# Pacing GpSimd's last row scatters by TensorE's steps, and moving the expert contributions behind them

## The chip, the cores and the metric

One core of one Trainium2 chip runs the whole program. The metric is the device time of one execution in microseconds (us). The median of three runs of the kernel before stands beside one execution that was profiled.

## The reference, cut to what matters

8192 rows of 128 float32 values pass through two layers. Layer 0 is cross attention with 16 heads and a dense mixture of six small experts. Layer 1 is cross attention with one head and a mixture of eight larger experts, of which each row uses two. Only the last block bears on the change:

```python
logits = x @ Wg
top_vals, top_idx = jax.lax.top_k(logits, 2)
probs = jax.nn.softmax(top_vals, axis=-1)
for e in range(8):
    u, v = x @ W1[e], x @ W2[e]
    y = (u * sigmoid(u) * v) @ W3[e]
    out = out + y * weights[..., e][..., None]
```

The kernel computes it sparsely: each row goes to its two experts alone.

## The kernel before, in words

**The stages.** The first stage (to about 320 us) is layer 0's attention. The second is a software pipeline over 16 groups of 512 rows, the fused loop over `STEPS` (19 rounds): layer 0's mixture, layer 1's attention, and the routing of layer 1's mixture. The third is the sparse stage, `sparse(t)` on each engine, which takes 142 tiles of 128 routed rows, one tile of one expert after the other. Its first 17 steps are written out by hand between the leftovers of groups 14 and 15 (their attention, statistics, routing).

**How a row reaches its expert.** GpSimd (POOL in the profile) sends each routed row to a table in HBM, `dispatch.rows` (`sorted_rows` in the trace), sorted by expert. `scatter(n, which)` issues for group n eight indirect DMAs of 128 rows (L1113; four for the first expert of each row, four for the second). The table has two halves, groups 0 to 7 and 8 to 15, and 71 tiles are planned for each half. Group 13, 14 and 15's scatters belong to the second half. The send buffers are double (`send[n % 2]`): ScalarE's `routed_rows(n)` writes them and waits in `group_sent(act, n - 2)` until the scatters of group n - 2 have landed; `number_rows(n)` on GpSimd waits for the same.

**A step of the sparse stage.** SyncE (SP) loads a tile's rows from the table into one of seven buffers (L1071; from tile 68 on it first waits for the scatters of groups 14 and 15). In step t TensorE multiplies tile t - 2 with its expert's first weights (L1748, eight records), transposes tile t (L1758), multiplies tile t - 4 with the second weights (L1767, four records in the trace) and raises `ends_mm`. VectorE (DVE) copies the transposed tile (L1293), multiplies gate and value, and writes the weighted result of tile t - 4 into `shares[(t - 4) % 32]` (L1309), raising `share_ready`; from tile 32 on, it first waits, once in four tiles, until the contributions that last used these buffers have landed (`kept`). ScalarE (ACT) applies the activation (L1517) and copies the next weights (L1524).

**Contributions.** For each tile GpSimd issues one indirect DMA (L1121) that writes the 128 rows of a share to `contributions` in HBM, at twice the row's number plus its choice. In the fused code's last rounds on GpSimd, i = 19, 20 and 21, the deviations of groups 14 and 15 (L258, L262), the scatters of groups 13, 14 and 15 and the contributions of tiles 0 to 3 and 4 to 11 stand in turn; tiles 12 to 141 follow. Each contribution waits for `share_ready` alone.

**The end.** From step 104 on SyncE loads pairs of contributions of groups 0 to 7 (L1041), and VectorE adds them in steps 108 to 139 (L1330). Groups 8 to 15 wait until all 142 contributions have landed (`blocks_kept(sp, BLOCKS)`); then SyncE loads them, VectorE adds (L1336, L1338) and ScalarE stores (L1028).

A wait on GpSimd is this pair:

```python
def wait_alone(eng, semaphore, value):
    eng.wait_ge(semaphore, value)
    eng.nop(nofuse=True)
```

Of the kernel before, what the change touches and what calls it, by code (L numbers as in the profile page):

```python
# [18 lines left out]
G = TILES // GT  # L19
# [14 lines left out]
DTILES = HALVES * HALF_TILES  # L34
# [27 lines left out]
# [4 lines that stand above are left out]
# [686 lines left out]
def within(n):  # L752
    return 0 <= n < G
# [161 lines left out]
def mixtures_and_attention(nc, sb, psum, sem, c, a, X, dispatch, out):  # L915
# [28 lines left out]
    ln2 = LayerNorm("r", sb, sem, c, X, own_rows=False)  # L944
# [38 lines left out]
    STEPS = range(G + 3)  # L983

    KH = HID1 // P
    HIDDEN, OUT = 2, 4
    KEEP = 32
# [8 lines left out]
    shares = [c.v_heads[i // (KEEP // 2)][:].rearrange("p g u s -> p (g u s)")[:, i % (KEEP // 2) * D:i % (KEEP // 2) * D + D]  # L996
              for i in range(KEEP)]
    token = sb("d_token", [P, KEEP], U32)
# [11 lines left out]
    hidden_mm, ends_mm, silu_done, h_ready, share_ready = (sem(f"d_{n}") for n in ("hidden_mm", "ends_mm", "silu_done", "h_ready", "share"))  # L1010
    kept = [sem(f"d_kept{i}") for i in range(8)]
    pair_loaded = [sem(f"d_pair_loaded{i}") for i in range(4)]
    added, stored = sem("d_added"), sem("d_stored")
    PAIRS_AT, ADDS_AT = 104, 108
    BLOCKS = -(-DTILES // 4)

    def blocks_kept(eng, blocks):

        for i in range(8):
            tiles = sum(min(4, DTILES - 4 * b) for b in range(i, blocks, 8))  # L1020
            eng.wait_ge(kept[i], 16 * tiles)  # L1021
# [9 lines left out]
    def group_sent(eng, n):  # L1031

        eng.wait_ge(dispatch.sent[n % 2], 16 * 2 * GT * (n // 2 + 1))

    with nc.Block() as block:
        @block.sync
        def _(sp):
            def load_pair(g):
                if g >= 4:
                    group_added(sp, g - 4)  # L1040
                sp.dma_start(both[g % 4], dispatch.contributions[bass.ts(g, 2 * GW), :].rearrange("(p t k) d -> p t k d", t=GT, k=2)  # L1041
                             ).then_inc(pair_loaded[g % 4], 16)
# [11 lines left out]
            for t in range(0, DTILES, 4):  # L1054
# [20 lines left out]
                if PAIRS_AT <= t < PAIRS_AT + 4 * GH:  # L1075
                    load_pair((t - PAIRS_AT) // 4)
            blocks_kept(sp, BLOCKS)
            for g in range(GH, G):
# [4 lines left out]
        @block.gpsimd  # L1083
        def _(pool):
            def spread_deviation(ln, n):
                if within(n):
                    ln.deviation(pool, n)
                    ln.offset(pool, n)

            def deviation1(n):  # L1090
                if within(n):
                    ln1.deviation(pool, n)

            def number_rows(n):

                if within(n):
                    if n >= 2:
                        group_sent(pool, n - 2)
                    for k in range(2):
                        last = pool.tensor_copy(send[n % 2][k][:, :, D], dispatch.places[:, k, bass.ts(n, GT)])  # L1100
                    last.then_inc(numbered, 1)

            def scatter(n, which):
                if within(n):
                    if which[0] == 0:
                        pool.wait_ge(numbered, n + 1)
                        pool.wait_ge(top1.op_done, top1.ops * (n + 1))
                        wait_alone(pool, place_step, PLACE_STEPS * (n + 1))
                    if which[0] == GT:
                        wait_alone(pool, second_row_ready, n + 1)  # L1110
                    for i in which:
                        k, j = i // GT, i % GT
                        pool.indirect_dma_start(dispatch.rows, bass.IndirectOffsetOnAxis(ap=slots[n % 2][:, k, j:j + 1], axis=0),  # L1113
                                                send[n % 2][k][:, j, :], None).then_inc(dispatch.sent[n % 2], 16)

            def keep_shares(b):

                tiles = range(4 * b, min(4 * b + 4, DTILES))
                for t in tiles:
                    wait_alone(pool, share_ready, t + 1)  # L1120
                    pool.indirect_dma_start(dispatch.contributions, bass.IndirectOffsetOnAxis(ap=token[:, t % KEEP:t % KEEP + 1], axis=0),  # L1121
                                            shares[t % KEEP], None).then_inc(kept[b % 8], 16)

            pool.memset(chosen[:].rearrange("p t e -> p (t e)"), 0.0).then_inc(set_up, 1)
            for i in range(G + 6):
                spread_deviation(ln2, i - 5)
                if i == G + 4:
                    keep_shares(0)
                if i == G + 5:
                    keep_shares(1)  # L1130
                    keep_shares(2)
                scatter(i - 6, (0, 1))
                deviation1(i - 3)
                scatter(i - 6, (2, 3))
                spread_deviation(ln, i + 1)
                scatter(i - 6, (4,))
                number_rows(i - 5)
                scatter(i - 6, (5, 6, 7))
            for b in range(3, BLOCKS):
                keep_shares(b)  # L1140
            blocks_kept(pool, BLOCKS)

        @block.vector
# [678 lines left out]
def build(nc, a, out):  # L1822
    with ExitStack() as ctx:
        def sb(name, shape, dt):
            return ctx.enter_context(nc.sbuf_tensor(name, shape, dt))

        def sem(name):
            return ctx.enter_context(nc.semaphore(name))

        X = sb("X", [P, TILES, D], F32)  # L1830
        c = Shared()
        dispatch = Dispatch(nc, sb, sem)
        load_constants(nc, sb, sem, c, a, dispatch)
        c.ln = LayerNorm("b", sb, sem, c, X)
        for phase, args in ((attention_of_layer0, (c, a, X, dispatch)), (mixtures_and_attention, (c, a, X, dispatch, out))):

            with ExitStack() as own:
                phase(nc, lambda n, s, d: own.enter_context(nc.sbuf_tensor(n, s, d)),
                      lambda n, s, d: own.enter_context(nc.psum_tensor(n, s, d)),
                      lambda n: own.enter_context(nc.semaphore(n)), *args)  # L1840
# [62 lines left out]
```

## Time and profile before

| what | us |
|---|---|
| median of three runs | 856.21 |
| lowest and highest of them | 850.5 and 856.99 |
| the profiled execution, its own time | 854.69 |
| the span of its trace | 852.9 |

The trace begins with the first instruction and ends with the last; 1.8 us of the profiled execution lie around it. All times below count from the start of the span. Busy time over the span: TensorE 781.3 us (92%), VectorE 721.7 (85%), ScalarE 575.0 (67%), GpSimd 473.8 (56%). These shares mix three stages with different limits, so each stretch is read by itself. "issue" as the end of an idle time means that the profile shows nothing that the engine waited for.

### The profile page before, as it was taken

The numbers are of one execution on the slowest core, as the hardware profiler recorded it, in microseconds if no ns is written. First come the engines' busy times: TensorE is split into PE (matmuls) and PEld (weight loads), VectorE is DVE, ScalarE is ACT, GpSimd is POOL, SyncE is SP. The second block draws the span as 40 slices with busy tenths as digits, with TensorE's granted clock in tenths as the row PEclk, the third lists the DMA queues.
The fourth block names the chain that finished last, engine by engine and source line by source line (L and its number), as shares of the span: only waits on it lengthen the run. The fifth ranks groups of instructions, "written<-read, shape, count | busy, mean of one in ns | idle before, by whom it ended". The sixth has DMA issues, their size and how long they took to land. (4 is left out here: it accounts for less than half of the span.)

```text
span 852.9 us, 26325 instructions
## 1 busy us (share of the span) xinstructions
PE 781.3 (92%) x8408; PEld 602.9 (71%) x8408; DVE 721.7 (85%) x3041; ACT 575.0 (67%) x1209; POOL 473.8 (56%) x504
## 2 busy tenths in 40 slices
PE   4999999999999987999999999988899999999960
PEld 2566666666666654677677766766789999999960
DVE  3789898888989886898999999987689888889965
ACT  2777777777877755588887888754656666666630
POOL 3445544445544501215677667757567777777770
PEclk9999999999999997999998999988899999999985
DMA  9100010000000002001111111113223443346738
GB/s 246 50 24 25 22 42 22 22 22 22 22 24 19 3 2 63 1 20 34 38 55 42 45 38 52 48 38 96 58 64 97 112 114 98 99 125 194 233 94 296
DMA packets 62211, 57.95 MB, mean 68 GB/s; under 512 B 10320, under 2 KB 52099, under 8 KB 62115
## 3 DMA queue, kind: packets, MB, share of 16 engines
q1 hardware_dynamic: 44547, 34.25, 14.9%
q0 software_dynamic: 8640, 17.84, 6.1%
q10 hardware_dynamic: 8928, 4.70, 1.9%
q8 instruction: 45, 0.74, 0.4%
q14 instruction: 51, 0.42, 0.2%
HBM read 32.74 MB, written 24.02 MB: 67 GB/s over the span
## 5 line engine op out<-in xcount | busy, mean ns | idle before, releaser
L1121 POOL DMA_INDIRECT contributions<-v_heads,d_token x142 | 142.3, 1002 | 45.2 <-issue 29.7
L1113 POOL DMA_INDIRECT sorted_rows<-r_send,r_slots x128 | 127.7, 998 | 50.3 <-issue 33.5
L1748 PE MATMUL bc_bank<-d_xT,d_w 128*128 128x128 f32 x1136 | 152.5, 278 | 0.1
L1748 PEld LDWEIGHTS bc_bank<-d_xT,d_w 128*128 128x128 f32 x1136 | 140.2, 194 | 0.6 <-issue 0.4
L1517 ACT ACTIVATE b_hidden<-bc_bank 128x256 f32<-128x256 f32 x142 | 54.6, 384 | 78.4 <-PE bc_bank L1748 76.3
L493 POOL TENSOR_SCALAR a_k_heads<-a_kT,first 128x512 f32<-128x512 f32 x60 | 93.3, 1573 | 0.8 <-ACT a_kT L546 0.8
L1524 ACT COPY d_w<-w 128x512 f32 x142 | 86.9, 612 | 2.5 <-issue 0.5
L570 ACT ACTIVATE a_probs<-a_scores 128x1024 f32<-128x1024 f32 x64 | 65.6, 1025 | 30.4 <-PE a_scores L672 30.3
L411 DVE TENSOR_REDUCE a_neg_max<-a_scores 128x16 f32<-128x1024 f32 x64 | 78.1, 1220 | 9.3 <-PE a_scores L662 7.9
L577 ACT COPY a_probsT<-a_probsT_bank 128x512 f32<-128x512 f32 x128 | 74.8, 584 | 13.3 <-PE a_probsT_bank L689 12.8
L689 PE MATMUL a_probsT_bank<-first,a_probs 128*128 128x128 f32 x512 | 79.7, 278 | 2.2 <-ACT a_probsT L577 0.3
L408 DVE TENSOR_REDUCE a_denom<-a_probs 128x16 f32<-128x1024 f32 x64 | 77.4, 1209 | 1.7 <-issue 1.3
L662 PE MATMUL a_scores<-a_k_heads,a_qT 32*64 32x256 f32 x1024 | 71.7, 395 | 3.0 <-issue 2.8
L484 POOL TENSOR_TENSOR X<-X,out_bias 128x512 f32 (+1 forms) x16 | 20.3, 1271 | 89.2 <-ACT a_xn L533 86.5
L689 PEld LDWEIGHTS a_probsT_bank<-first,a_probs 128*128 128x128 f32 x512 | 57.6, 141 | 12.4 <-issue 5.8
L1293 DVE COPY d_xT<-bc_bank 128x128 f32<-128x128 f32 x142 | 41.1, 290 | 26.8 <-PE bc_bank L1767 23.9
L1593 PE MATMUL bc_bank<-b_xnT,w 128*128 128x512 f32 x96 | 55.9, 699 | 0.0
L1309 DVE TENSOR_SCALAR v_heads<-bc_bank,d_ends 128x128 f32<-128x128 f32 x142 | 48.9, 344 | 0.5 <-PE bc_bank L1767 0.5
L1644 PE MATMUL bc_bank<-w,b_weighted 128*128 128x128 f32 x384 | 48.3, 284 | 0.0
L662 PEld LDWEIGHTS a_scores<-a_k_heads,a_qT 32*64 32x64 f32 x1024 | 33.5, 133 | 19.9 <-issue 10.3
L1644 PEld LDWEIGHTS bc_bank<-w,b_weighted 128*128 128x128 f32 x384 | 45.3, 196 | 1.9 <-issue 0.6
L1767 PE MATMUL bc_bank<-w_in,b_hidden 128*128 128x128 f32 x288 | 45.0, 280 | 0.5 <-DVE v_heads L1309 0.5
(215 smaller groups left out, 1904.1 us busy)
## 6 DMA issues: line engine op xcount, KB each, us to landing
d_rows<-sorted_rows SPq DMA_DIRECT2D x142, 65.0 KB
X<-in_x SPq DMA_DIRECT2D x16, 256.0 KB, 3.1
b_hidden<-contributions SPq DMA_DIRECT2D x8, 512.0 KB, 4.5
b_weighted<-contributions SPq DMA_DIRECT2D x8, 512.0 KB, 4.9
out_x<-X ACTq DMA_DIRECT2D x16, 256.0 KB
ctxT<-in_ctx_T SPq DMA_DIRECT2D x16, 192.0 KB, 3.0
c_ctxT<-in_ctx_T SPq DMA_DIRECT2D x16, 192.0 KB, 2.4
contributions<-v_heads,d_token POOLq DMA_INDIRECT x142
```

The source lines that it names most:

```text
L408: dve.reduce_sum(denom[:], probs[u % 2][:].rearrange("p (h k) -> p h k", k=S), AX_X).then_inc(sum_done, 1)
L411: dve.tensor_reduce(neg_max[:], scores[u % 2][:].rearrange("p a (h k) -> p (a h) k", k=S), AX_X, ALU.max, negate=True).then_inc(max_done, 1)
L493: last = pool.tensor_scalar(keys_of_head(par, j), kT[:], c.head_of_group[:, j:j + 1], None, ALU.mult)
L570: act.activation(probs[(u + 1) % 2][:], scores[(u + 1) % 2][:].rearrange("p a n -> p (a n)"), ACT.Exp, scale=SCALE0).then_inc(exp_done, 1)
L577: act.copy(probsT[u % 2][:, half * HU // 2:(half + 1) * HU // 2, :].rearrange("p u q -> p (u q)"), probsT_bank[:]).then_inc(pT_ev, 1)
L662: last = pe.matmul(scores[u % 2][S * b:S * b + S, s, bass.ts(h, 4 * S)], qT[par][rows_in, h, tile, :], k_heads[par][rows_in, tile, h].rear ...
L689: last = pe.transpose(probsT_bank[:, bass.ts(k, P)], probs[u % 2][:, bass.ts(half * HU // 2 + k, P)], c.ident[:])
L1113: pool.indirect_dma_start(dispatch.rows, bass.IndirectOffsetOnAxis(ap=slots[n % 2][:, k, j:j + 1], axis=0), send[n % 2][k][:, j, :], None) ...
L1121: pool.indirect_dma_start(dispatch.contributions, bass.IndirectOffsetOnAxis(ap=token[:, t % KEEP:t % KEEP + 1], axis=0), shares[t % KEEP], ...
L1524: act.copy(w12[t % 3][:], c.w12[:, bass.ds(experts[t % 4], 1)].rearrange("d a i h -> d (a i h)")).then_inc(w12_ready, 1)
L1644: last = pe.matmul(y[:, bass.ts(j, P)], weighted[n % 2][:, k, bass.ts(j, P)], c.w2_0[:, k, :], start=(k == 0), stop=(k == C0 - 1))
L1748: last = pe.matmul(uv[m % 2][:, bass.ts(i, P)], w12[m % 3][:, bass.ts(i, P)], xT[m % 4][:], start=True, stop=True)
```

## The change

GpSimd's program past the fused loop is written out anew; nothing else changes. The loop now runs 19 rounds instead of 22. Behind it the scatters of groups 13, 14 and 15 each wait, through `after_step`, for the end of one further TensorE step: steps 0 to 7, 8 to 15 and 16 to 23. `number_rows(14)` stands ahead of group 13's scatters, and the deviation of group 15 between their sixth and seventh. All 142 contributions stand behind the last scatter. Contribution t waits for its share as before, and also for the end of TensorE's step t + 5 + max(0, 19 - t // 6): step 24 for tile 0, step 29 for tiles 5 and 6, six tiles in five steps from there on, and step t + 5 from tile 114 on.

```diff
+    BEHIND, CATCH_UP = 19, 6
...
-            def keep_shares(b):
-
-                tiles = range(4 * b, min(4 * b + 4, DTILES))
-                for t in tiles:
-                    wait_alone(pool, share_ready, t + 1)
-                    pool.indirect_dma_start(dispatch.contributions, bass.IndirectOffsetOnAxis(ap=token[:, t % KEEP:t % KEEP + 1], axis=0),
-                                            shares[t % KEEP], None).then_inc(kept[b % 8], 16)
+            def after_step(step):
+
+                wait_alone(pool, ends_mm, min(step, DTILES + OUT - 1) + 1)
+
+            def scatter_paced(n, pieces, step):
+                for i in pieces:
+                    after_step(step + i - pieces[0])
+                    scatter(n, (i,))
+
+            def keep_share(t):
+
+                wait_alone(pool, share_ready, t + 1)
+                after_step(t + OUT + 1 + max(0, BEHIND - t // CATCH_UP))
+                pool.indirect_dma_start(dispatch.contributions, bass.IndirectOffsetOnAxis(ap=token[:, t % KEEP:t % KEEP + 1], axis=0),
+                                        shares[t % KEEP], None).then_inc(kept[t // 4 % 8], 16)
...
-            for i in range(G + 6):
+            for i in STEPS:
                 spread_deviation(ln2, i - 5)
-                if i == G + 4:
-                    keep_shares(0)
-                if i == G + 5:
-                    keep_shares(1)
-                    keep_shares(2)
...
-            for b in range(3, BLOCKS):
-                keep_shares(b)
+            spread_deviation(ln2, 14)
+            number_rows(14)
+            scatter_paced(13, range(0, 6), 0)
+            spread_deviation(ln2, 15)
+            scatter_paced(13, range(6, 8), 6)
+            scatter_paced(14, range(0, 8), 8)
+            number_rows(15)
+            scatter_paced(15, range(0, 8), 16)
+            for t in range(DTILES):
+                keep_share(t)
```

The first place is GpSimd's program around group 15's deviation (`r_rstd`, `r_minus_mean`; the rows `sorted_rows<-r_send1` are group 13's scatters). Before:

```order
L1113 DMA sorted_rows<-r_send1_0,r_slots1 69376x130 [waits r_place_step,r_numbered,r_op_done]
L1113 DMA sorted_rows<-r_send1_0,r_slots1 69376x130 x3
L1113 DMA sorted_rows<-r_send1_1,r_slots1 69376x130 [waits r_second_row]
L1100 COPY r_send0_0<-places 128x4 [waits sent0]
L1100 COPY r_send0_1<-places 128x4
L1113 DMA sorted_rows<-r_send1_1,r_slots1 69376x130 x3
L258 TENSOR_TENSOR r_rstd<-r_variance,minus_half 128x4 [waits r_stats_done]
L262 TENSOR_TENSOR r_minus_mean<-r_negated,r_rstd 128x4 [waits r_rstd_done]
L1121 DMA contributions<-v_heads0,d_token 20224x128 [waits d_share] x4
```

All eight scatters of group 13 stand ahead of the deviation there. After:

```order
L1101 COPY r_send0_0<-places 128x4 [waits sent0]
L1101 COPY r_send0_1<-places 128x4
L1114 DMA sorted_rows<-r_send1_0,r_slots1 69376x130 [waits d_ends_mm,r_place_step,r_numbered,r_op_done]
L1114 DMA sorted_rows<-r_send1_0,r_slots1 69376x130 [waits d_ends_mm] x3
L1114 DMA sorted_rows<-r_send1_1,r_slots1 69376x130 [waits d_ends_mm,r_second_row]
L1114 DMA sorted_rows<-r_send1_1,r_slots1 69376x130 [waits d_ends_mm]
L258 TENSOR_TENSOR r_rstd<-r_variance,minus_half 128x4 [waits r_stats_done]
L262 TENSOR_TENSOR r_minus_mean<-r_negated,r_rstd 128x4 [waits r_rstd_done]
L1114 DMA sorted_rows<-r_send1_1,r_slots1 69376x130 [waits d_ends_mm] x2
```

The last two scatters of group 13 have moved behind the deviation of group 15, and the contributions are gone from here.

The second place is what follows on GpSimd: the scatters of group 14 (`r_send0`) and 15 (`r_send1`) and the contributions. Before:

```order
L1121 DMA contributions<-v_heads0,d_token 20224x128 [waits d_share] x4
L1113 DMA sorted_rows<-r_send0_0,r_slots0 69376x130 [waits r_place_step,r_numbered,r_op_done]
L1113 DMA sorted_rows<-r_send0_0,r_slots0 69376x130 x3
L1113 DMA sorted_rows<-r_send0_1,r_slots0 69376x130 [waits r_second_row]
L1100 COPY r_send1_0<-places 128x4 [waits sent1]
L1100 COPY r_send1_1<-places 128x4
L1113 DMA sorted_rows<-r_send0_1,r_slots0 69376x130 x3
L1121 DMA contributions<-v_heads0,d_token 20224x128 [waits d_share] x8
L1113 DMA sorted_rows<-r_send1_0,r_slots1 69376x130 [waits r_place_step,r_numbered,r_op_done]
L1113 DMA sorted_rows<-r_send1_0,r_slots1 69376x130 x3
L1113 DMA sorted_rows<-r_send1_1,r_slots1 69376x130 [waits r_second_row]
```

Twelve contributions stand ahead of or between these scatters. After, with the first 16 contributions:

```order
L1114 DMA sorted_rows<-r_send0_0,r_slots0 69376x130 [waits d_ends_mm,r_place_step,r_numbered,r_op_done]
L1114 DMA sorted_rows<-r_send0_0,r_slots0 69376x130 [waits d_ends_mm] x3
L1114 DMA sorted_rows<-r_send0_1,r_slots0 69376x130 [waits d_ends_mm,r_second_row]
L1114 DMA sorted_rows<-r_send0_1,r_slots0 69376x130 [waits d_ends_mm] x3
L1101 COPY r_send1_0<-places 128x4 [waits sent1]
L1101 COPY r_send1_1<-places 128x4
L1114 DMA sorted_rows<-r_send1_0,r_slots1 69376x130 [waits d_ends_mm,r_place_step,r_numbered,r_op_done]
L1114 DMA sorted_rows<-r_send1_0,r_slots1 69376x130 [waits d_ends_mm] x3
L1114 DMA sorted_rows<-r_send1_1,r_slots1 69376x130 [waits d_ends_mm,r_second_row]
L1114 DMA sorted_rows<-r_send1_1,r_slots1 69376x130 [waits d_ends_mm] x3
L1130 DMA contributions<-v_heads0,d_token 20224x128 [waits d_share,d_ends_mm] x16
```

The same 16 scatters come first, each with a wait of its own for a step, and every contribution comes later.

## Rows read from the trace of the kernel before

**Rows 1.** Chain that ended last: start us, us, what.

```profile
829.89 2.23 DMA contributions<-v_heads,d_token
...
832.31 3.53 DMA b_hidden<-contributions
...
848.46 0.69 DVE X L1338
```

**Rows 2.** Timeline of GpSimd: start us, us, instruction, idle time before it.

```profile
611.40 0.99 POOL L1113 DMA_INDIRECT sorted_rows<-r_send,r_slots  x1 [0.15 <-issue]
...
621.76 0.20 POOL L262 TENSOR_TENSOR r_minus_mean<-r_negated,r_rstd 128x4 f32<-128x4 f32 x1
622.49 1.03 POOL L1121 DMA_INDIRECT contributions<-v_heads,d_token  x1 [0.54 <-DVE v_heads L1309]
...
628.09 0.96 POOL L1121 DMA_INDIRECT contributions<-v_heads,d_token  x1 [0.30 <-issue]
629.36 0.96 POOL L1113 DMA_INDIRECT sorted_rows<-r_send,r_slots  x1 [0.30 <-issue]
630.62 0.96 POOL L1113 DMA_INDIRECT sorted_rows<-r_send,r_slots  x1 [0.30 <-issue]
...
660.99 0.96 POOL L1121 DMA_INDIRECT contributions<-v_heads,d_token  x1 [0.30 <-issue]
...
782.26 1.08 POOL L1121 DMA_INDIRECT contributions<-v_heads,d_token  x1 [0.30 <-DVE v_heads L1309]
...
821.00 0.98 POOL L1121 DMA_INDIRECT contributions<-v_heads,d_token  x1 [0.30 <-DVE v_heads L1309]
...
829.89 0.96 POOL L1121 DMA_INDIRECT contributions<-v_heads,d_token  x1 [0.30 <-issue]
```

**Rows 3.** Timeline of VectorE: the last share, tile 141.

```profile
825.55 0.35 DVE L1309 TENSOR_SCALAR v_heads<-bc_bank,d_ends 128x128 f32<-128x128 f32 x1 [0.54 <-PE bc_bank L1767]
```

**Rows 4.** Windows: busy us (x count) of PE, PEld, DVE, ACT, POOL; clock; DMA.

```profile
622.00:626.00 4.00, 4.00 (x23) 4.00 (x23) 2.14 (x11) 1.64 (x4) 1.49 (x2) 0.57 0.19 50
...
680.00:700.00 20.00, 20.00 (x182) 20.00 (x180) 16.50 (x74) 12.91 (x28) 15.34 (x16) 1.00 0.44 120
...
780.00:800.00 20.00, 20.00 (x181) 20.00 (x180) 20.00 (x88) 12.81 (x28) 15.73 (x15) 1.00 0.78 221
```

**Rows 5.** Timeline of TensorE: ends of steps 7, 8, 9, 24, 29, 141 and 145.

```profile
621.64 0.30 PE L1758 MATMUL bc_bank<-first,d_rows 128*128 128x128 f32 x1 [1.95 <-DVE d_xT L1293]
621.78 0.77 PE L1767 MATMUL bc_bank<-w_in,b_weighted 128*128 128x128 f32 x4
622.35 1.92 PE L1748 MATMUL bc_bank<-d_xT,d_w 128*128 128x128 f32 x8
...
624.27 1.06 PE L1767 MATMUL bc_bank<-w_in,b_hidden 128*128 128x128 f32 x4
...
626.37 0.61 PE L1767 MATMUL bc_bank<-w_in,b_hidden 128*128 128x128 f32 x4
626.96 0.66 PE L1686 MATMUL bc_pair<-first,r_send 128*128 128x128 f32 x4
...
650.29 0.61 PE L1767 MATMUL bc_bank<-w_in,b_hidden 128*128 128x128 f32 x4
...
658.33 0.61 PE L1767 MATMUL bc_bank<-w_in,b_hidden 128*128 128x128 f32 x4
...
820.63 0.61 PE L1767 MATMUL bc_bank<-w_in,b_hidden 128*128 128x128 f32 x4
...
824.83 0.68 PE L1767 MATMUL bc_bank<-w_in,b_hidden 128*128 128x128 f32 x4 [0.46 <-DVE v_heads L1309]
```

**Rows 6.** One line's waits on GpSimd's queue (L65), 630.7 to 639.3 us.

```profile
L65 POOLq EVENT_SEMAPHORE  x8: 17/17/17, 630.8 to 639.0; - x8
```

**Rows 7.** Timeline of ScalarE around routed rows of group 15.

```profile
624.74 0.62 ACT L1524 COPY d_w<-w 128x512 f32 x1
625.26 1.64 ACT L274 ACTIVATE r_send<-X,r_minus_mean,r_rstd 128x128 f32<-128x128 f32 x4
```

## The prediction

> **What bounds the kernel now.** I read the chain of waits from its end first. It runs back from the last add on VectorE through the loads of contributions to the landing of the last contribution: issued on GpSimd at 829.89, landed 2.23 us later, first load at 832.31 [rows 1]. Nothing of groups 8 to 15 can be added before, so everything behind the last issue, 852.9 - 829.89 = 23.0 us, hangs on that one instruction.
>
> The timelines of GpSimd and VectorE say why it was issued so late. Its share was ready at 825.55 + 0.35 = 825.90 [rows 3], 4.0 us earlier. GpSimd was behind: from 660.99 (tile 12, the thirteenth L1121) to 829.89 (tile 141) it issues 130 contributions with never more than 0.31 us between two [rows 2]. The 0.30 us is no wait for data, since scatters that wait for nothing have it too (630.62). So one issue costs 0.96 + 0.30 = 1.27 us in a row.
>
> The windows show the other engine that is full, TensorE: 20.00 of 20 us, at the full clock, granted 1.00 (2.4 GHz), from 680 to 700 [rows 4]. Counting transposes from step 0, step 29 ends at 658.94 and step 141 at 821.24 [rows 5]: (821.24 - 658.94) / 112 = 1.449 us a step. TensorE sets the pace of the shares, GpSimd the time of the last contribution. GpSimd's 1.27 is shorter than a step, so it catches up: tile 12's share is made in step 16, about 8 x 1.449 ahead of the end of step 24 at 650.90 [rows 5], so it goes out some 21 us behind; tile 141 only 4.0. Between 782.26 and 821.00, where VectorE also adds (20.00 of 20 us at 780 to 800 [rows 4]), 27 issues take 38.74 us, 1.435 each [rows 2], about a step: there it catches up no more.
>
> So a later start of GpSimd's row of issues is not forgiven unless it falls below what catching up can mend, and 4.0 us are already unmended.
>
> **The change part by part.**
>
> *The contributions start later.* Before, GpSimd had issued 12 contributions among the scatters when it came to tile 12 at 660.99. After, tile 0 waits for step 24, which ends at 650.29 + 0.61 = 650.90, and the last paced scatter, after step 23, is out just before. Tiles 0 to 5 go one to a step, so tile 5 follows step 29: 658.94 and about 0.28 for the wake-up (an estimate, a little under the 0.30 between issues), 659.2. From there the schedule allows six tiles in five steps, 5 x 1.449 = 7.25 us, and GpSimd needs 6 x 1.27 = 7.60: it can't keep the schedule, and works back to back from tile 6 on. Tile 12 comes at 659.2 + 7 x 1.266 = 668.1, against 660.99: **7.1 us later**. From tile 12 both kernels have the same 129 issues back to back with the same cost in the same places: those 7.1 us, some five or six issues, fall behind 821.00, at 1.27 like those there now. The schedule doesn't hold them: tile 113 is due after step 119, 789.4, and goes out at about 798 (before, tile 107 at 782.26 and six more at 1.435; then 7.1 on top). The share doesn't either: it is ready earlier still. So the last issue moves from 829.89 to 837.0. With the adds of groups 0 to 7 hidden under the steps as before, the 23.0 us behind it stay.
>
> *The second wait of a contribution*, and the wait of each paced scatter. Nearest row: the scatter at 629.36 has three waits and a no-operation where 630.62 has none, and both come 1.27 us after the issue ahead of them [rows 2]. The waits' own rows say why: the eight waits of tiles 4 to 11 ran at 630.8 to 639.0, 17 ns each, while their DMAs started at 639.83 and later [rows 6]. The queue of GpSimd passes its waits ahead of the DMAs, so they cost nothing while GpSimd is behind. The other end is a DMA behind a vector operation: 0.54 us with a wait, at 622.49, and 0.15 without, at 611.40 [rows 2], so 0.39 for a wait, times 136 contributions 53 us. That one stands behind an empty queue. I take 0, by the nearest row; a wait can't make an issue shorter, so nothing lies below.
>
> *Group 13's last two scatters behind the deviation of group 15.* Queued behind them on GpSimd is nothing that TensorE needs soon, but ScalarE's routed rows of group 15 wait for all eight to land. The deviation ends as before at 621.76 + 0.20, and the sixth scatter, after step 5, is out long before. The seventh takes the place of the contribution at 622.49, the eighth follows at 622.49 + 1.03 + 0.30 = 623.8 (step 7 ended at 621.78 + 0.77 = 622.55 [rows 5]) and lands, by the 2.23 us of rows 1, at 626.1. ScalarE began these rows at 625.26, right behind a copy [rows 7]; now 0.8 us later. TensorE's transposes of them began at 626.96, when step 9 ended [rows 5]; the rows then end at 626.1 + 1.64 = 627.7, so TensorE stands **0.8 us**, and every later step and GpSimd's start with it. The lower end is 0, if the eighth lands 0.8 us faster; the upper 0.8 + 1.5, with the clock, as follows.
>
> *That clock.* Step 7 stood 1.95 us, and in 622 to 626 the granted clock was 0.57, mostly the lower level, 1.2 GHz [rows 4]; step 8 took from 622.35 to 625.33, 2.98 us instead of 1.449 [rows 5], so 1.5 more. The Trainium skill ("TensorE: Matmul & The Clock Gate", Part 1) says that the lower clock is the default and that activity alone releases it, which the trace bears out here; by this rule the new gap could bring another such stretch and the rise would be 9.4 us instead of 7.9. I take no drop, as the gap is under half of that one.
>
> *What costs nothing.* Scatters of groups 14 and 15: after steps 8 to 23, done by about 651, while before the last went out just ahead of 660.99; SyncE asks for them only at tile 68. `kept`: tile 3, issued after step 27 at about 656 (steps 24 to 29 take 1.61 each) and landed by 659, is needed at step 36, 658.94 + 7 x 1.449 = 669; 10 us of cover, and growing. The first half's loads need tile 71: 660.99 + 59 x 1.27 + 7.1 + 2.2 = 745, and are issued from step 104 - 7 on, at 658.94 + 68 x 1.449 = 757 or later.
>
> *Sum.* 7.1 + 0.8 = 7.9 us on the profiled execution's 854.69 (its span 852.9 and 1.8 around it): **862.6**. The median is 1.5 above that execution; from it the same rise gives 864.1.
>
> **The rivals.**
>
> *GpSimd keeps the schedule: not slower.* If the 0.30 us ahead of an issue were a wait, as the view has it for some (VectorE's `v_heads` at 782.26), an issue would cost 0.96, six 5.8, under five steps. The contributions would then end with TensorE: step 145 at 824.83 + 0.68 = 825.51 [rows 5], 0.28 and 0.8 for the stand, 826.6 instead of 829.89: 3.3 less, 851.4. Against it: the 0.30 before scatters that wait for nothing. It decides from an issue of under 1.21 us (7.25 / 6) on. Chance 0.10.
>
> *Waits that are not passed ahead.* With two waits, a pair of records of 17 ns might be paid on each of 136 contributions: 0.034 x 136 = 4.6 us on top, 867.2. For it: GpSimd is the engine that decides, so any price counts 136 times. Against it: three waits at 629.36 cost nothing. Chance 0.12; 0.03 more for a part of the 0.39.
>
> *The clock falls in the new gap*: 862.6 + 1.5 = 864.1. For it: the drop at 622; against it: shorter gap, busy steps around it. Chance 0.15.
>
> *The early steps run freer.* TensorE's gaps before 640 could shrink if scatters hindered them; but those gaps end on VectorE and ScalarE (the 1.95 by `d_xT`), not on a DMA. To gain over 1% it would have to mend 7.9 and 8.5 us more. Chance 0.03.
>
> **How the numbers follow.** The forecast, GpSimd late by 7.1 and TensorE by 0.8, has 0.57, with 860 to 865 as its own range. With the waits' 4.6 and the clock's 1.5 together 868.7, and with half of the rise mended and the runs' own spread of some 3 us, 856; 856 to 869 leaves out the first rival and the far end of the waits. About 1% (8.6 us) is what a measurement of this kernel tells from no change. The rise of 7.9 lies just under it: of the forecast's 0.57 I count 0.40 within and 0.17 slower. Within get also 0.08 of the first rival, 0.05 of the clock and 0.01: 0.54. Slower get 0.15 of the waits and 0.10 of the clock: 0.42. Faster keeps 0.04.
>
> **What would show it.** In the changed kernel's timeline of GpSimd tile 0 should stand at 651 to 652.5, tile 12 near 669, and no gap over 0.31 from tile 6 to 141; the last issue near 837.8 with the last share at 826.7; the chain should again run over that DMA with 23 us behind. ScalarE should wait for scatters ahead of group 15's rows, and TensorE stand about 0.8 us before its transposes. It is wrong if GpSimd waits for steps anywhere past tile 20, if an issue costs under 1.21 or over 1.30 us ahead of 780, or if the last contribution goes out within 2 us of its share.

## The result and the profile after

The changed kernel takes 864.67 us (median of 10 runs, 860.91 to 867.92), the kernel before beside it on the same chip 854.43 (10 runs, 849.99 to 856.99). The ratio is 1.0127, with a 95% interval from 1.0099 to 1.0156: slower by 10.8 us, with 8.5 to 13.3 in the interval. The two medians themselves stand 10.2 us apart. The profiled execution took 865.99 us, its span 864.2.

The chain that ended last in the changed kernel (start us, us, what):

```profile
838.46 0.30 issue
838.77 0.96 POOL contributions L1130
...
841.29 2.22 DMA contributions<-v_heads,d_token
...
844.55 6.10 DMA b_weighted<-contributions
```

It is the chain of [rows 1] again, over the same last DMA, issued at 841.29 instead of 829.89: 11.4 us later. Behind it stand 22.9 us, against 23.0 before, so the whole rise of the profiled run lies ahead of this one issue. The chain now runs through seven further issues of GpSimd, back to back (from 832.46 on).

VectorE's last share of the changed kernel:

```profile
829.40 0.35 DVE L1321 TENSOR_SCALAR v_heads<-bc_bank,d_ends 128x128 f32<-128x128 f32 x1 [0.54 <-PE bc_bank L1779]
```

It is ready at 829.75, so the last issue comes 11.5 us behind its share; before, 4.0 [rows 3]. TensorE and VectorE gave 3.85 us of the rise (825.55 to 829.40), GpSimd the other 7.55.

GpSimd's timeline of the changed kernel (the last two scatters of group 13, the last scatter, tiles 0, 5, 6 and 12, and the last issue):

```profile
625.22 1.03 POOL L1114 DMA_INDIRECT sorted_rows<-r_send,r_slots  x1 [0.55 <-issue]
626.55 0.96 POOL L1114 DMA_INDIRECT sorted_rows<-r_send,r_slots  x1 [0.30 <-issue]
...
654.05 0.96 POOL L1114 DMA_INDIRECT sorted_rows<-r_send,r_slots  x1 [0.49 <-issue]
655.49 0.96 POOL L1130 DMA_INDIRECT contributions<-v_heads,d_token  x1 [0.48 <-issue]
...
663.55 0.96 POOL L1130 DMA_INDIRECT contributions<-v_heads,d_token  x1 [0.49 <-issue]
664.81 0.96 POOL L1130 DMA_INDIRECT contributions<-v_heads,d_token  x1 [0.30 <-issue]
...
672.38 0.96 POOL L1130 DMA_INDIRECT contributions<-v_heads,d_token  x1 [0.30 <-issue]
...
841.29 0.96 POOL L1130 DMA_INDIRECT contributions<-v_heads,d_token  x1 [0.30 <-issue]
```

From the last scatter to tile 5 the idle time ahead of an issue is 0.48 and more: GpSimd waits for TensorE's steps. From tile 6 on it is 0.30 to 0.32, and stays so to the end: the schedule of six tiles in five steps is never the limit again. Tile 12 comes 11.39 us after its place in [rows 2].

TensorE's and ScalarE's timelines of the changed kernel (step 0's transpose, step 6's, the end of step 9, the transposes of group 15's routed rows, the end of step 29; then ScalarE's routed rows of group 15):

```profile
606.05 0.30 PE L1770 MATMUL bc_bank<-first,d_rows 128*128 128x128 f32 x1 [0.15 <-ACT values L1503]
...
620.81 0.27 PE L1770 MATMUL bc_bank<-first,d_rows 128*128 128x128 f32 x1
...
629.09 0.61 PE L1779 MATMUL bc_bank<-w_in,b_hidden 128*128 128x128 f32 x4
630.68 0.66 PE L1698 MATMUL bc_pair<-first,r_send 128*128 128x128 f32 x4 [0.98 <-ACT r_send L274]
...
662.18 0.61 PE L1779 MATMUL bc_bank<-w_in,b_hidden 128*128 128x128 f32 x4
```

```profile
628.98 1.65 ACT L274 ACTIVATE r_send<-X,r_minus_mean,r_rstd 128x128 f32<-128x128 f32 x4 [0.83 <-DMA sorted_rows<-r_send,r_slots]
```

ScalarE waits 0.83 us for group 13's scatters to land, and TensorE 0.98 us for ScalarE; in [rows 5, 7] neither waited.

Before, steps 0 and 6 had their transposes here:

```profile
603.37 0.30 PE L1758 MATMUL bc_bank<-first,d_rows 128*128 128x128 f32 x1 [0.15 <-ACT values L1491]
...
618.09 0.27 PE L1758 MATMUL bc_bank<-first,d_rows 128*128 128x128 f32 x1
```

Step 0 itself starts at 606.05, against 603.37. That is 2.7 us of the profiled rise in a part of the program that the change doesn't touch. The windows of the fused loop show where (columns as in [rows 4]); first the changed kernel:

```profile
475.00:488.00 13.00, 13.00 (x49) 9.96 (x47) 9.19 (x50) 6.80 (x14) 9.94 (x13) 0.50 0.19 58
```

then the kernel before:

```profile
475.00:488.00 13.00, 12.62 (x89) 9.87 (x86) 11.94 (x70) 10.34 (x22) 9.96 (x13) 0.87 0.15 48
```

The granted clock was 0.50, the lower level, through 13 us of it, and TensorE did 49 matmuls there instead of 89. Such a stretch stands in five of the nine profiles taken for this study, that of the kernel before with a second wait among them (471 to 484 us: 0.50, 49 matmuls), so the change alone doesn't bring it. How often either kernel falls into it, and why, one profile of each doesn't tell. Over the nine executions step 0's transpose starts between 597.01 and 606.05 us, with the same program ahead of it. So from here on the last issue is counted from step 6's transpose of the same execution: 829.89 - 618.09 = 211.80 before, 841.29 - 620.81 = 220.48 after, 8.7 us more. That lies within the interval of the timed difference, near its lower end; the 2 us between it and 10.8 stay open.

### The profile page after: what moved, and what is told of

Its sections match the earlier page's. It is cut to its first block and busy times, and to the rows that moved or that the text cites. A ratio compares the mean times of both kernels' runs of the same rounds, so it can differ in the third digit from the quotient of the medians.

```text
span 864.2 us, 26491 instructions
## 1 busy us (share of the span) xinstructions
PE 780.9 (90%) x8408; PEld 603.4 (70%) x8408; DVE 721.1 (83%) x3041; ACT 574.0 (66%) x1209; POOL 472.1 (55%) x504
## 5 line engine op out<-in xcount | busy, mean ns | idle before, releaser
L1605 PE MATMUL bc_bank<-b_xnT,w 128*128 128x512 f32 x96 | 53.0, 666 | 0.9 <-DVE b_weighted L1176 0.9
```

## The experiments

**Theory of the late start.** From group 15's deviation on, GpSimd has 158 DMAs to issue at 1.27 us each, and is hardly ever idle before. Every microsecond of idle time that the change puts there, and every issue that it moves into that stretch, is paid at the end. **Rivals:** the further waits have a price at each issue; pacing the scatters is itself the cost, whatever stands behind them.

### The second wait alone

```diff
 wait_alone(pool, share_ready, t + 1)
+wait_alone(pool, ends_mm, t + 1)
```

> The kernel before with a second wait ahead of each of the 142 contributions, for a step of TensorE that has long ended. Late start: 0, ratio 1.000, 1.27 us from issue to issue ahead of 780 us. Rival, the wait has a price: 0.034 us each make 4.8 us, ratio 1.006 and 1.30 us from issue to issue; 0.39 us each would make 53 us.

Measured: ratio 0.9978 (0.9953 to 1.0003). Three issues of its timeline and its last:

```profile
701.13 0.96 POOL L1122 DMA_INDIRECT contributions<-v_heads,d_token  x1 [0.30 <-PE bc_bank L1768]
702.39 0.96 POOL L1122 DMA_INDIRECT contributions<-v_heads,d_token  x1 [0.30 <-issue]
703.66 0.96 POOL L1122 DMA_INDIRECT contributions<-v_heads,d_token  x1 [0.30 <-DVE v_heads L1310]
...
829.92 0.96 POOL L1122 DMA_INDIRECT contributions<-v_heads,d_token  x1 [0.30 <-issue]
```

1.26 and 1.27 us from issue to issue, as in [rows 2]. A wait that is met has no price here; that rival falls. The last issue is 212.57 behind step 6's transpose (617.35), 0.8 more than before, though the timed runs show no rise. So one profiled execution can differ from another by about that much in this count, and a difference of that size says little.

### The scatters paced, the contributions at their old places

```diff
+for t in range(4):
+    keep_share(t)
 scatter_paced(14, range(0, 8), 8)
 number_rows(15)
+for t in range(4, 12):
+    keep_share(t)
 scatter_paced(15, range(0, 8), 16)
-for t in range(DTILES):
+for t in range(12, DTILES):
     keep_share(t)
```

with `after_step` taken out of `keep_share`.

> The changed kernel with its paced scatters, but the contributions of tiles 0 to 3 and 4 to 11 back ahead of the scatters of groups 14 and 15, and no step waits on contributions. Late start: GpSimd is never idle between group 15's deviation and the last issue, and the scatters' step waits are met before their turn; only the two scatters of group 13 that now stand behind the deviation are two more issues in that full stretch, 2 x 1.27 = 2.5 us later at the end; ratio 1.003. TensorE stands about 1 us ahead of its transposes of group 15 as in the changed kernel, which does not add, since GpSimd sets the end. Rival, pacing the scatters is itself the cost: most of the rise stays, ratio 1.008 or more.

Measured: ratio 1.0017 (0.9991 to 1.0042). GpSimd's timeline at tiles 0 and 141:

```profile
626.09 0.96 POOL L1129 DMA_INDIRECT contributions<-v_heads,d_token  x1 [0.30 <-issue]
...
831.90 0.96 POOL L1129 DMA_INDIRECT contributions<-v_heads,d_token  x1 [0.30 <-issue]
```

Step 6's transpose is at 619.05 there, so the last issue is 212.85 behind it: 1.05 more than before and not the 2.5 of the two issues that were counted, since GpSimd was idle 1.1 us less (table below). With work standing between them, the paced scatters of groups 14 and 15 find their steps already ended. Pacing alone is not the cost.

### The new order alone, without any step wait

```diff
-scatter_paced(13, ...)
+scatter(13, (0, 1, 2, 3))
...
-scatter_paced(14, range(0, 8), 8)
+scatter(14, (0, 1, 2, 3))
...
-scatter_paced(15, range(0, 8), 16)
+scatter(15, (0, 1, 2, 3))
+scatter(15, (4, 5, 6, 7))
```

with `after_step` taken out of `keep_share`, and group 13's scatters ahead of the deviation as before.

> The kernel before with all contributions behind the last scatter and no step waits anywhere: the new order alone. Late start: group 14's scatters run from 622.5 to 632.6, then GpSimd is idle until the places of group 15 are there at about 638.3; its scatters end at 648.7 and tile 12 goes out at about 664.0 instead of 660.99, 3.0 us later: ratio 1.0035. So of the changed kernel's rise about a third would be the order and the rest the step waits. Rival, the order alone is the whole cost: ratio 1.009 or more.

Measured: ratio 1.0062 (1.0034 to 1.0089). Group 15's first scatter, tiles 0, 12 and 141:

```profile
632.46 1.02 POOL L1114 DMA_INDIRECT sorted_rows<-r_send,r_slots  x1 [4.37 <-DVE r_slots L1211]
...
642.64 1.48 POOL L1129 DMA_INDIRECT contributions<-v_heads,d_token  x1 [0.31 <-DVE v_heads L1324]
...
658.64 0.96 POOL L1129 DMA_INDIRECT contributions<-v_heads,d_token  x1 [0.30 <-issue]
...
828.51 0.96 POOL L1129 DMA_INDIRECT contributions<-v_heads,d_token  x1 [0.30 <-issue]
```

GpSimd waits 4.37 us for group 15's places: the time that tiles 4 to 11 filled before. The last issue is 216.87 behind step 6's transpose (611.64), 5.1 more than before. That is over the 3.0 expected, but below the changed kernel. Tile 12 comes 4.1 us later by this count, 0.8 of it since the first 12 issues of contributions took 16.0 us (642.64 to 658.64) and not 15.2; the row from there to tile 141 took 169.87 us instead of 168.90. So the order alone makes more of the rise than the third that was expected: 5.1 of 8.7 us by the traces, about half by the two ratios.

### The contributions behind, but not paced

```diff
 wait_alone(pool, share_ready, t + 1)
-after_step(t + OUT + 1 + max(0, BEHIND - t // CATCH_UP))
```

> The changed kernel with the contributions behind the last scatter, but without their wait for a step. Theory of the late start: GpSimd issues back to back from the last scatter on, so tile 12 follows that scatter by 13 issues of 1.27 us, 16.5 us, instead of 18.3 in the changed kernel; the last issue comes 1.9 us earlier than there, and of its rise of about 8.6 us (1.0%, without the 2.7 us that its profiled run lost ahead of the sparse stage) 6.8 stay: ratio 1.008 to the kernel before. Rival, the second wait has a price: 4.6 us or more of the rise go, ratio 1.005 or less, and the distance between two issues past tile 12 falls below that of the changed kernel.

Measured: ratio 1.0094 (1.0068 to 1.0120). Tiles 0, 12 and 141:

```profile
652.92 0.96 POOL L1129 DMA_INDIRECT contributions<-v_heads,d_token  x1 [0.30 <-issue]
...
668.71 0.96 POOL L1129 DMA_INDIRECT contributions<-v_heads,d_token  x1 [0.30 <-DVE v_heads L1320]
...
837.59 0.96 POOL L1129 DMA_INDIRECT contributions<-v_heads,d_token  x1 [0.30 <-issue]
```

219.17 behind step 6's transpose (618.42), 1.3 less than the changed kernel, against 1.9 expected. From issue to issue it is 1.27 as there, so a step wait has no price at each issue. What these waits do cost comes by the first six, and it is small: 1.3 us by one trace of each kernel, and the two timed intervals overlap.

### A later start

```diff
-BEHIND, CATCH_UP = 19, 6
+BEHIND, CATCH_UP = 24, 6
```

> The changed kernel with the first contribution behind step 29 instead of 24 (BEHIND is 24). Late start: every contribution comes 5 steps of 1.449 us, 7.2 us, later than in the changed kernel, and the end with it: its rise of about 8.6 us grows to about 15.9, ratio 1.0185. Tile 3 goes out after step 32 and is needed at step 36, so no share buffer is waited for. Rival, a fixed price of the waits or of the scatters' pacing: the ratio stays at that of the changed kernel, 1.010 to 1.013.

Measured: ratio 1.0198 (1.0147 to 1.0249). Step 6's transpose, then tiles 0 and 141:

```profile
616.92 0.27 PE L1770 MATMUL bc_bank<-first,d_rows 128*128 128x128 f32 x1
```

```profile
659.40 0.96 POOL L1130 DMA_INDIRECT contributions<-v_heads,d_token  x1 [8.51 <-PE bc_bank L1779]
...
844.71 0.96 POOL L1130 DMA_INDIRECT contributions<-v_heads,d_token  x1 [0.30 <-issue]
```

The last issue is 227.78 behind that transpose, 7.3 more than the changed kernel for five steps of 1.449. GpSimd stands idle 8.51 us ahead of tile 0, and the end pays for it in full. This is the plainest evidence for the theory: a start moved by itself moves the end by as much.

### Group 13's scatters back ahead of the deviation

```diff
 spread_deviation(ln2, 14)
-number_rows(14)
-scatter_paced(13, range(0, 6), 0)
-spread_deviation(ln2, 15)
-scatter_paced(13, range(6, 8), 6)
+scatter(13, (0, 1, 2, 3))
+scatter(13, (4,))
+number_rows(14)
+scatter(13, (5, 6, 7))
+spread_deviation(ln2, 15)
```

> The changed kernel with group 13's eight scatters unpaced and ahead of group 15's deviation, as before; everything else as changed. Late start: ScalarE's routed rows of group 15 no longer wait for a landing and TensorE's transposes of them follow step 9 at once, so steps 10 and later, and with them every paced issue, come 1.0 to 1.1 us earlier; the rest of the rise, about 7.5 us, stays: ratio 1.009 against 1.010 to 1.013 of the changed kernel. Rival, the stall is no part of the end: ratio as in the changed kernel.

Measured: ratio 1.0075 (1.0046 to 1.0105). ScalarE's routed rows of group 15, TensorE's transposes of them, and the last issue:

```profile
624.10 1.65 ACT L274 ACTIVATE r_send<-X,r_minus_mean,r_rstd 128x128 f32<-128x128 f32 x4
```

```profile
625.80 0.66 PE L1699 MATMUL bc_pair<-first,r_send 128*128 128x128 f32 x4 [0.39 <-ACT r_send L274]
```

```profile
836.32 0.96 POOL L1130 DMA_INDIRECT contributions<-v_heads,d_token  x1 [0.30 <-issue]
```

ScalarE no longer waits for a landing. TensorE still stands 0.39 us in this execution, 0.6 less than in the changed kernel. The last issue is 219.79 behind step 6's transpose (616.53): 0.7 less than the changed kernel, where 1.0 to 1.1 was expected. The two timed intervals overlap, and 0.7 us is no more than the 0.8 that the kernel with a second wait showed without a rise in time. That TensorE's stall goes is shown; that the end comes earlier by it isn't.

### Two contributions in GpSimd's idle time: an attempt to beat both

Before, GpSimd waits 5.65 us for group 15's statistics, between 614.9 and 620.6. Two shares are ready before it ends (tile 0's at 614.4, tile 1's at 617.2).

```diff
+if i == G + 4:
+    keep_shares(0, 0, 2)
 spread_deviation(ln2, i - 5)
 if i == G + 4:
-    keep_shares(0)
+    keep_shares(0, 2, 4)
```

> The kernel before with the contributions of tiles 0 and 1 ahead of group 15's deviation, in the 5.65 us in which GpSimd waits for VectorE's statistics. Late start: two issues of 1.27 us leave the stretch in which GpSimd is never idle, so the last issue comes 2.5 us earlier, at about 827.4, and up to 3.7 if the pause of 2.0 us ahead of tile 1 falls into that wait as well; the last share at 825.9 allows no more. Ratio 0.996 to 0.997. Rival, the end hangs on TensorE's steps alone: ratio 1.000.

Measured: ratio 1.0001 (0.9979 to 1.0022), no gain. GpSimd's timeline, at tiles 0 and 1 and group 15's deviation, and around 806 us:

```profile
615.32 0.96 POOL L1121 DMA_INDIRECT contributions<-v_heads,d_token  x1 [1.90 <-DVE v_heads L1311]
620.25 0.97 POOL L1121 DMA_INDIRECT contributions<-v_heads,d_token  x1 [3.98 <-DVE r_variance L254]
621.25 1.05 POOL L258 TENSOR_TENSOR r_rstd<-r_variance,minus_half 128x4 f32<-128x4 f32 x1
...
805.62 0.96 POOL L1121 DMA_INDIRECT contributions<-v_heads,d_token  x1 [0.56 <-issue]
809.32 1.30 POOL L1121 DMA_INDIRECT contributions<-v_heads,d_token  x1 [2.74 <-DVE v_heads L1311]
810.92 1.16 POOL L1121 DMA_INDIRECT contributions<-v_heads,d_token  x1 [0.30 <-DVE v_heads L1311]
...
831.11 0.95 POOL L1121 DMA_INDIRECT contributions<-v_heads,d_token  x1 [0.30 <-issue]
```

Tile 1's issue came only at 620.25 and put the deviation off: it starts 1.13 us behind its statistics (ready at 620.12), before 0.15. So not all of that time was idle. Still tile 12 went out at 656.61, 4.4 us ahead of [rows 2], and from about 770 on GpSimd kept up with the shares: nearly every issue stands 0.75 or 0.76 us behind its share, with mostly 0.3 to 0.6 us of idle time ahead of it. Then one gap of 2.74 us put it back where the kernel before is, and in the stretch of the adds it doesn't catch up. The share that the issue at 809.32 writes was there earlier:

```profile
806.06 0.34 DVE L1311 TENSOR_SCALAR v_heads<-bc_bank,d_ends 128x128 f32<-128x128 f32 x1
```

So the gap is not VectorE's, though the view names it; it is taken up under the last heading. The aim itself was too high, too. In the kernel before the last five shares (tiles 137 to 141) are ready between 822.23 and 825.90, 3.7 us, where four distances between issues are 5.1 us. A GpSimd only 0.75 us behind tile 137's share would issue tile 141 at 822.23 + 0.75 + 4 x 1.27 = 828.1, an estimate from these rows: of the 4.0 us at the end some 1.8 are to be had, and not the 2.5 to 3.7 that were expected. No version tried here beats the kernel before.

### The account

The idle time is what the gaps in GpSimd's timeline have over 0.31 us each, summed from the end of group 15's deviation to the last issue; N is the number of DMAs in that stretch; "last" is the last issue counted from step 6's transpose.

| kernel | N | idle us | last us | against before | ratio |
|---|---|---|---|---|---|
| before | 158 | 1.9 | 211.8 | | |
| second wait | 158 | 2.1 | 212.6 | +0.8 | 0.9978 |
| paced, old places | 160 | 0.8 | 212.9 | +1.1 | 1.0017 |
| two early | 156 | 7.7 | 213.3 | +1.5 | 1.0001 |
| order alone | 158 | 6.2 | 216.9 | +5.1 | 1.0062 |
| behind, not paced | 160 | 7.0 | 219.2 | +7.4 | 1.0094 |
| group 13 ahead | 158 | 10.6 | 219.8 | +8.0 | 1.0075 |
| changed | 160 | 8.8 | 220.5 | +8.7 | 1.0127 |
| later start | 160 | 15.9 | 227.8 | +16.0 | 1.0198 |

For the changed kernel, two more issues of 1.27 and 6.9 us more of idle time are 9.4 us, against 8.7 found. For the later start they are 2.5 and 14.0, 16.5 against 16.0. The issues' own mean duration moves by under 0.02 us, 3 us over the row, and takes up the rest. The scatters' step waits, the order and the wait of contributions are three ways to the same idle time, so their parts don't add: the order alone 5.1, with the scatters paced and group 13's last two behind the deviation 7.4, with the contributions paced as well 8.7. With one trace of each kernel, steps of about 1 us between these rows can't be told from chance; the later start's 7.3 us can, and so can the gap between the paced scatters at their old places and every version with the contributions behind them.

## Why the prediction was right, and where it was off

The forecast of 862.6 us has a range from 856 to 869, and the 864.67 measured lies in it, and in the forecast's own 860 to 865. The rise itself was put too low: 7.9 us lies just under the timed interval of 8.5 to 13.3. What the forecast said would show did so in the main:

- **What bounds the kernel.** "A later start of GpSimd's row of issues is not forgiven": the run with the later start shows it, 7.3 us at the end for a start put off by five steps, 7.2 us. From tile 6 on no gap over 0.32 us stands in the changed kernel's row; 0.31 was forecast, and three are 0.32.
- **The contributions start later, 7.1 us.** Free of TensorE's share of the delay (11.39 less 2.7 ahead of step 0 and 1.15 within the steps) tile 12 comes 7.5 us later. The 0.4 us too little are the wake-up, taken as 0.28: step 29 ends at 662.18 + 0.61 = 662.79, and tile 5 goes out at 663.55, 0.76 later. For the same reason tile 0, at 655.49 less 2.7, stands just past its 651 to 652.5.
- **The second wait at nothing.** Borne out by the second wait alone. Its cover was named rightly: in the changed kernel too the queue of GpSimd passes its waits ahead of the DMAs, 17 ns each.
- **Group 13's scatters, 0.8 us.** The chain was as told: eighth scatter, landing, ScalarE, TensorE. It measured 0.98 us of TensorE. What it gave the end by itself can't be told from chance, 0.7 us in the run that takes it back. What the sum left out is that these two scatters also become two more issues in the full row; there they fell into time in which GpSimd then waits for steps anyway, and only with the contributions at their old places do they show.
- **The clock.** The rival of a further drop didn't come. The changed kernel's windows over the gap (629.70 to 630.68) and behind it, in the columns of [rows 4]:

```profile
629.00:634.00 5.00, 4.02 (x37) 3.83 (x36) 2.77 (x12) 4.06 (x11) 1.75 (x2) 1.00 0.17 40
634.00:640.00 6.00, 5.83 (x56) 5.66 (x55) 5.41 (x35) 3.75 (x10) 3.82 (x5) 1.00 0.30 78
```

The granted clock stays at 1.00, 2.4 GHz, through and behind a gap of 0.98 us. The Trainium skill ("TensorE: Matmul & The Clock Gate", Part 1), which has the lower clock as the state that activity releases, doesn't say that every gap brings it back, and here one of 0.98 us didn't.

**The chances.** The most weight stood on a change within 1% (0.54), with 0.42 on slower by more; the ratio of 1.0127 is the latter, with the bound of 1% just inside its interval. So the odds leaned the wrong way, by a sum that was too small. The term that was small is the sum itself: 7.9 us, where the trace, counted from step 6, has 8.7 (0.4 of the wake-up, 0.35 of TensorE's steps), and the timed runs 10.8. The last 2 us are not explained by any run here. The executions' own spread ahead of the sparse stage, 9 us in step 0's start over nine profiles, is larger than that.

## What to carry to other kernels

An engine that is late by 4 us at the end of a row of issues without gaps is the bound, though its busy share is 56% and another engine shows 20.00 of 20: read how far its last instruction stands behind the data it needs. How much of that can be won is another question: it takes the times of the last few data as well, here 1.8 of 4.0 us. Work that such an engine could do early is its reserve. A wait that holds it back "until there is room" spends that reserve, and whether it returns depends on its own rate against the step's: here 1.27 against 1.45 us, and 1.43 against 1.45 where VectorE is full. There the distance from share to issue doesn't shrink: in the kernel before it stays at 3.05 to 3.20 us from tile 109 to tile 134.

## What the runs showed of the hardware that was not expected

**GpSimd's queue stops at times, and a row of DMAs hides it.** At the gap of 2.74 us in the kernel with two early contributions, and at the same place of the program before, the waits on GpSimd's queue stand 2.67 us apart, with no wait unmet in the first. The waits' rows over the two stretches, first two early contributions (three waits: 804.9, 806.4, 809.1), then before:

```profile
L65 POOLq EVENT_SEMAPHORE  x3: 17/17/17, 804.9 to 809.1; - x3
```

```profile
L65 POOLq EVENT_SEMAPHORE  x2: 17/17/17, 804.9 to 807.6; - x2
```

Before, the DMAs went on at 1.4 us all through it:

```profile
805.14 1.08 POOL L1121 DMA_INDIRECT contributions<-v_heads,d_token  x1 [0.30 <-DVE v_heads L1309]
806.52 1.13 POOL L1121 DMA_INDIRECT contributions<-v_heads,d_token  x1 [0.30 <-issue]
807.96 1.15 POOL L1121 DMA_INDIRECT contributions<-v_heads,d_token  x1 [0.30 <-DVE v_heads L1309]
```

There the queue held issues whose waits had passed before the stop, since GpSimd was 3.1 us behind its shares. With every issue 0.75 us behind its share nothing was held, and the stop came through. Such stops of 2.7 to 3.1 us stand at two more places before, one of them the gap of 2.02 us ahead of tile 1. What stops the queue was not tried and stays open.

**An issue lasts longer in a row than alone.** In the stretch of the adds an issue back to back takes 1.08 to 1.22 us in the kernel before, but 0.96 in the kernel with two early contributions as long as gaps stand ahead of them (0.56 us at 805.62), and 1.16 once the row is back to back (810.92); VectorE is as full there (23.00 of 23 us from 782 to 805 in both). That VectorE and GpSimd share a port that one of them holds while the other stands is stated by the Trainium skill ("SBUF — State Buffer", Terms); the traces show the longer issues where VectorE is full, but no run here takes VectorE's work away, so the cause was not tried.
